# Opening stage: x tiles loaded first, eight staging slots, Q and K of block 0 with the input chunk as the outer loop

**Profile.** How to read it: one execution, slowest core, us unless ns; L and a number is a source line. 1 busy time by engine, 2 the same in 40 slices (tenths; PEclk the granted TensorE clock), 3 DMA queues, 4 the chain that set the end, 5 groups by cost and what they waited for, 6 DMA issues and landing times.

```text
span 694.0 us, 10198 instructions; the slowest of 8 cores (682.0 to 694.0 us)
## 1 busy us (share of the span) xinstructions
PE 554.3 (80%) x3248; PEld 322.1 (46%) x3248; DVE 421.0 (61%) x862; ACT 283.0 (41%) x404; POOL 53.4 (8%) x83
## 2 busy tenths in 40 slices
PE   0023889794888889999998999478699898989897
PEld 0022445452554655566664666244245453535452
DVE  4656523246663675486946458513478797978772
ACT  2004546320662856473444576565114142322421
POOL 3000000010110011011200010000000101010000
PEclk9999889987799999999998999889989999999999
DMA  7869829994554665774681087112404041221120
GB/s 219 237 202 302 263 92 262 300 227 144 193 151 146 244 219 166 238 224 133 181 289 44 34 257 256 61 61 92 128 1 182 1 141 42 95 88 61 66 92 34
DMA packets 31059, 107.04 MB, mean 154 GB/s; under 512 B 4944, under 2 KB 5392, under 8 KB 31008
## 3 DMA queue, kind: packets, MB, share of 16 engines
q1 hardware_dynamic: 28960, 101.20, 45.0%
q0 software_dynamic: 2048, 5.21, 2.8%
HBM read 88.58 MB, written 17.81 MB: 153 GB/s over the span
## 4 chain that ended last, share of the span: by engine, by line
PE 47%; DVE 22%; DMA 16%; issue 7%; ACT 5%; DVEq 1%; SPq 1%; POOL 1%; ACTq 0%; POOLq 0%
PE PD L259 10%; PE PD L341 9%; PE PD L269 5%; PE PD L428 5%; PE PA L428 5%; DMA st<-wmod 5%; PE PA L311 4%; DVE q L616 3%; DVE st L636 2%; PE PT L228 2%; DVE acc L509 2%; DMA gate<-x2d 2%; DVE bst L455 2%; DVE h L485 2%; DMA st<-wq 2%
## 5 line engine op out<-in xcount | busy, mean ns | idle before, releaser
L259 PE MATMUL PD<-h,wt 128*128 128x420 bf16 (+2 forms) x640 | 130.1, 360 | 20.3 <-ACT wt L763 11.0
L259 PEld LDWEIGHTS PD<-h,wt 128*128 128x128 bf16 x640 | 64.5, 104 | 74.7 <-issue 32.6
L269 PE MATMUL PD<-wt,h 128*120 128x512 bf16 (+1 forms) x320 | 78.7, 404 | 0.0
L763 ACT CAST wt<-st 128x1024 bf16<-128x1024 f32 x48 | 49.9, 1045 | 61.5 <-DMA st<-wq 51.6
L509 DVE SCALAR_TENSOR_TENSOR acc<-st,c_s,acc 128x1024 f32<-128x1024 f32 x42 | 53.8, 1281 | 18.9 <-DMA st<-wmod 17.7
L341 PE MATMUL PD<-wt,av 128*128 128x512 bf16 (+1 forms) x272 | 65.2, 397 | 0.0
L897 POOL TENSOR_TENSOR mv<-mv,c_nh 128x1 f32<-128x1 f32 (+1 forms) x34 | 28.0, 824 | 460.6 <-DVE mv L460 460.6
L583 DVE TENSOR_TENSOR xc<-PD,xc 128x512 f32<-128x512 f32 (+1 forms) x34 | 23.3, 689 | 59.9 <-PE PD L341 54.0
L228 PE MATMUL PT<-c_id,xn 128*128 128x128 bf16 (+1 forms) x248 | 20.4, 229 | 48.9 <-DVE xn L469 48.8
L269 PEld LDWEIGHTS PD<-wt,h 128*120 128x120 bf16 (+1 forms) x320 | 43.5, 140 | 29.4 <-issue 6.8
L545 DVE TENSOR_SCALAR k<-PD 128x420 bf16<-128x420 f32 (+1 forms) x40 | 23.9, 600 | 47.5 <-PE PD L259 47.4
(11 more groups left out here) (105 smaller groups left out, 829.6 us busy)
## 6 DMA issues: line engine op xcount, KB each, us to landing
st<-wmod SPq DMA_DIRECT2D x48, 512.0 KB, 5.8
xt<-x_in SPq DMA_DIRECT2D x16, 512.0 KB, 7.5
st<-wk SPq DMA_DIRECT2D x16, 512.0 KB, 7.3
st<-wv SPq DMA_DIRECT2D x16, 512.0 KB, 4.9
xc<-x_in SPq DMA_DIRECT2D x16, 512.0 KB, 5.1
x2d<-xc SPq DMA_DIRECT2D x16, 512.0 KB, 3.2
out<-st SPq DMA_DIRECT2D x16, 512.0 KB, 3.0
xt<-x2d SPq DMA_DIRECT2D x9, 512.0 KB, 5.9
```

Source lines behind the costliest of these rows:

```text
L259: m = t.matmul(out=ps[:, 0:n], lhsT=w[:, 1024 * ct + 128 * ot:1024 * ct + 128 * ot + 128], rhs=hb[b % 3][:, CW * ct + lo:CW * ct + lo + n] ...
L269: mm = t.matmul(out=ps[0:m, 0:512], lhsT=hb[b % 3][:, CW * ct + g0:CW * ct + g0 + m], rhs=wt[2][:, 1024 * ct + 512 * hf:1024 * ct + 512 * ...
L763: a.copy(out=wt[w][:, 1024 * ct:1024 * ct + 1024], in_=st[n % 4][:]).then_inc(a_cast, 1)
```

**Starting point.**

| what | value |
|---|---|
| median of 3 runs | 693.11 us (691.0 to 694.27) |
| profiled execution | 695.59 us, span of its slowest core 694.0 us (cores 682.0 to 694.0) |
| TensorE busy | 554.3 us (80%), granted clock 0.943 on the slowest core |
| VectorE, ScalarE busy | 421.0 us (61%), 283.0 us (41%) |
| TensorE busy in the first 6 of 40 slices, tenths | 0 0 2 3 8 8 |
| GB/s in the first 10 slices of 17.35 us | 219 237 202 302 263 92 262 300 227 144 |
| chain that ended last | PE 47%, DVE 22%, DMA 16%, issue 7%, ACT 5% |
| L509, one modulation pass on VectorE | 42 of 1281 ns |
| L763, one cast on ScalarE | 48 of 1045 ns, 61.5 us idle before them, 51.6 of it ended by the load of wq |

**Reference program.**

```python
mod = (_silu(L0_c) @ L0_wmod).reshape(L0_c.shape[0], 6, 1, -1)
sa, ca, ga, sb, cb, gb = (mod[:, 0], mod[:, 1], ..., mod[:, 5])
ga = (2 * (ga >= 0) - 1) * jnp.maximum(jnp.abs(ga), 0.25)      # gb likewise
h = _layernorm(x, axis=-1) * (1 + ca) + sa
# _L0_attn_ref: q, k, v = h @ Wq.T, h @ Wk.T, h @ Wv.T (8 heads of 128), chunks of 12 queries
# with 24 keys each, relative-position term from position_embeddings @ Wrel.T,
# tanh softcap, softmax, and @ Wpost.T
x = x + ga * _L0_attn_ref(h, ...)
h = _layernorm(x, axis=-1) * (1 + cb) + sb
x = x + gb * _L0_ffn_ref(h, ...)       # out = sigmoid(xr @ Wr) * (relu(xk @ Wk)^2 @ Wv)
```

**Modification.** The first four x tiles are loaded ahead of all staged pieces (tile 3 in `xc[0]`). The first 56 pieces go through eight slots, the four new ones in `wt[3]`, which holds Wpost later. wmod's sa is summed in `gt` instead of `acc`. Q of block 0 and seven of the eight K units of block 0 run with the input chunk `ct` outermost, over eight (seven) PSUM banks. Tile 3 is evicted by ScalarE, tiles 0 to 2 by VectorE. ScalarE casts wv pieces one after each Q eviction of block 1.

```diff
+EARLY = 56
+    stage_buf = [t[:] for t in st] + [wt[3][:, 2048 * i:2048 * i + 2048].bitcast(F32) for i in range(4)]
+    def slot_of(n):
+        return n % 8 if n < EARLY else (n - EARLY) % 4
+    def before_in_slot(n):
+        return n - 8 if n < EARLY else (EARLY - 8 + n - EARLY if n < EARLY + 4 else n - 4)
     def xbuf(n):
+        if n == 3:
+            return xc[0], s_xc[0], 0
...
 (tensor)
         column(1, "sa")
-        for i in range(8):
-            qk_unit("q", 0, i)
-            if i in (2, 4, 6):
-                transposes(3 + i // 2)
+        qp = [pd(("q", 0, i), a_q, i + 1) for i in range(3)]
+        qp += [PA[1][:, 512:1024], PT[:].bitcast(F32), PA[0][:, 0:512], PA[0][:, 512:1024], PA[1][:, 0:512]]
+        def q_first(ct, ots):
+            for ot in ots:
+                m = t.matmul(out=qp[ot][:, 0:BLK[0][1]], lhsT=wt[0][:, 1024 * ct + 128 * ot:1024 * ct + 128 * ot + 128],
+                             rhs=hb[0][:, CW * ct + 12:CW * ct + 12 + BLK[0][1]], start=(ct == 0), stop=(ct == 7))
...
+        for ct in range(3):
+            t.wait_ge(d_h0, ct + 1)
+            t.wait_ge(a_h0, ct + 1)
+            t.wait_ge(a_cast, USE_NO["wq"] + ct + 1)
+            q_first(ct, range(4))
+        t.wait_ge(d_h0, 8)
+        t.wait_ge(a_h0, 8)
+        for ct in range(3):
+            q_first(ct, range(4, 7))
+        t.wait_ge(a_h0, 9)
+        for ct in range(3):
+            q_first(ct, range(7, 8))
+        for ct in range(3, 8):
+            t.wait_ge(a_cast, USE_NO["wq"] + ct + 1)
+            q_first(ct, range(8))
+        kp = [pd(("k", 0, i), d_k, i + 1) for i in range(3)]
+        kp += [PA[0][:, 0:512], PA[0][:, 512:1024], PA[1][:, 0:512], PA[1][:, 512:1024]]
+        for ct in range(8):
+            t.wait_ge(a_cast, USE_NO["wk"] + ct + 1)
+            for ot in range(7):
+                if ct == 0 and ot >= 3:
+                    t.wait_ge(a_q, (6, 7, 8, 4)[ot - 3])
+                m = t.matmul(out=kp[ot][:, 0:BLK[0][1] + 12], ...)
...
+            if ct in (0, 2, 4):
+                transposes(4 + ct // 2)
+        qk_unit("k", 0, 7)
         for i in range(8):
             qk_unit("q", 1, i)
-        for i in range(16):
-            qk_unit("k", i // 8, i % 8)
+        for i in range(8):
+            qk_unit("k", 1, i)
 (vector)
         norm(0)
+        mod("ca", 0)
         stats(2)
         norm(1)
-        mod("ca", 0)
+        mod("ca", 1)
+        stats(3)
         norm(2)
-        for ct in range(1, 8):
+        mod("ca", 2)
+        norm(3)
+        for ct in range(3, 8):
             mod("ca", ct)
-        stats(3)
-        norm(3)
         column(0, "ca")
         for ct in range(8):
             mod("sa", ct)
         column(1, "sa")
-        for n in range(4):
-            evict(n)
+        v.wait_ge(d_col, 2)
+        v.wait_ge(p_tr, 4)
+        for ct in range(8):
+            for n in (0, 1, 2):
+                i = h0_evict(n, ct)
+            i.then_inc(d_h0, 1)
         v.wait_ge(s_ld["tm"], 16)
-        for n in (4, 5, 6):
-            stats(n)
-            norm(n)
-            evict(n)
+        stats(4)
+        stats(5)
+        norm(4)
+        stats(6)
+        norm(5)
+        evict(4)
+        norm(6)
+        evict(5)
+        evict(6)
 (scalar)
+        cast("wq", 0)
+        a.wait_ge(d_col, 2)
+        a.wait_ge(p_tr, 4)
         for ct in range(8):
+            h0_evict(3, ct, 0).then_inc(a_h0, 1)
+            if ct in (2, 5):
+                cast("wq", (ct + 1) // 3)
+        for ct in range(8):
+            i = h0_evict(3, ct, 1)
+        i.then_inc(a_h0, 1)
+        for ct in range(3, 8):
             cast("wq", ct)
         for i in range(8):
             q_evict(0, i)
             cast("wk", i)
         for i in range(8):
             q_evict(1, i)
-            if i >= 4:
-                cast("wv", i - 4)
-        for i in range(4, 8):
             cast("wv", i)
 (sync)
         load_x(2)
-        for n in range(8):
+        load_x(3)
+        for n in range(24):
             stage(n)
-        load_x(3)
-        for n in range(8, 16):
-            stage(n)
-        for n in range(16, 24):
-            stage(n)
-        const("tm", cTM, tm_in)
         load_x(4)
         load_x(5)
+        for n in range(24, 28):
+            stage(n)
         load_x(6)
-        for n in range(24, 32):
+        const("tm", cTM, tm_in)
+        for n in range(28, 32):
             stage(n)
```

More of the change, by code:

```diff
@@ L134, in build_program @@
     s_ld = {n: sem("ld_" + n) for n in ("c", "pds", "id", "pos", "mask", "tm", "mur", "muk")}
-    s_st = [sem(f"st_full{i}") for i in range(4)]
+    s_st = [sem(f"st_full{i}") for i in range(8)]
     s_xt = [sem(f"xt_full{i}") for i in range(3)]
@@ L155, in build_program @@
     a_re, a_ka, a_th = sem("act_relu"), sem("act_ka"), sem("act_tanh_r")
+    d_h0, a_h0 = sem("dv_h0"), sem("act_h0")
     g_pow, g_z = sem("pool_pow"), sem("pool_zero")
@@ L160, in h3, with fill_of @@
         return buf[:].rearrange("p (c w) -> p c w", c=8)[:, :, a:a + n]
+    stage_buf = [t[:] for t in st] + [wt[3][:, 2048 * i:2048 * i + 2048].bitcast(F32) for i in range(4)]
+    def slot_of(n):
+        return n % 8 if n < EARLY else (n - EARLY) % 4
+    def fill_of(n):
+        return n // 8 + 1 if n < EARLY else EARLY // 8 + (n - EARLY) // 4 + 1
+    def before_in_slot(n):
+        return n - 8 if n < EARLY else (EARLY - 8 + n - EARLY if n < EARLY + 4 else n - 4)
     def xbuf(n):
+        if n == 3:
+            return xc[0], s_xc[0], 0
         if n < NTILE:
-            return xt[n % 3], s_xt[n % 3], n // 3
+            return (xt[n], s_xt[n], 0) if n < 3 else (xt[(n - 4) % 3], s_xt[(n - 4) % 3], (n - 4) // 3 + 1)
         t = n - NTILE
         if t // 3 % 2 == 0:
-            return xt[t % 3], s_xt[t % 3], len([m for m in range(NTILE) if m % 3 == t % 3]) + t // 6
+            return xt[t % 3], s_xt[t % 3], (6, 5, 5)[t % 3] + t // 6
         return (gt, acc, xc[1])[t % 3], s_xf[t % 3], t // 6
@@ L223, in transposes @@
             if n >= 4:
-                t.wait_ge(d_he, n if n > 4 else 1)
+                t.wait_ge(*((d_he, n - 4) if n > 4 else (a_q, 5)))
             if n == 0:
@@ L236, in column @@
             ps = pd(("col", i), d_col, i + 1)
+            sums = gt if name == "sa" else acc
             for j in range(8):
-                m = t.matmul(out=ps[:, j:j + 1], lhsT=acc[:, 128 * j:128 * j + 128], rhs=c1F[:, 0:1],
+                m = t.matmul(out=ps[:, j:j + 1], lhsT=sums[:, 128 * j:128 * j + 128], rhs=c1F[:, 0:1],
                              start=True, stop=True)
@@ L250, in qk_unit @@
             bn = BLK[b][1]
-            if ot == 0:
-                t.wait_ge(d_he, LN_HI[b])
+            if ot == 0 and b:
+                t.wait_ge(d_he, LN_HI[b] - 4)
                 t.wait_ge(a_cast, USE_NO["w" + kind] + 8)
@@ L304, in scores @@
                 t.wait_ge(a_ln, gn)
-            else:
-                t.wait_ge(d_he, 4)
             for h in range(H):
@@ L359, in tensor @@
         column(1, "sa")
-        for i in range(8):
-            qk_unit("q", 0, i)
-            if i in (2, 4, 6):
-                transposes(3 + i // 2)
+        qp = [pd(("q", 0, i), a_q, i + 1) for i in range(3)]
[4 more added lines that the diff above has]
+                             rhs=hb[0][:, CW * ct + 12:CW * ct + 12 + BLK[0][1]], start=(ct == 0), stop=(ct == 7))
+                BANK[("q", 0, ot)] = qp[ot]
+                if ct == 7:
+                    m.then_inc(p_q, 1)
+        for ct in range(3):
[20 more added lines that the diff above has]
+                    t.wait_ge(a_q, (6, 7, 8, 4)[ot - 3])
+                m = t.matmul(out=kp[ot][:, 0:BLK[0][1] + 12],
+                             lhsT=wt[1][:, 1024 * ct + 128 * ot:1024 * ct + 128 * ot + 128],
+                             rhs=hb[0][:, CW * ct:CW * ct + BLK[0][1] + 12], start=(ct == 0), stop=(ct == 7))
+                BANK[("k", 0, ot)] = kp[ot]
+                if ct == 7:
+                    m.then_inc(p_k, 1)
+            if ct in (0, 2, 4):
+                transposes(4 + ct // 2)
+        qk_unit("k", 0, 7)
         for i in range(8):
             qk_unit("q", 1, i)
-        for i in range(16):
-            qk_unit("k", i // 8, i % 8)
+        for i in range(8):
+            qk_unit("k", 1, i)
         relk()
@@ L470, in norm, with h0_evict @@
                             scalar2=mv[n % 3][0:r, 3:4], op0=ALU.subtract, op1=ALU.mult).then_inc(d_xn, 1)
+        def h0_evict(n, ct):
+            b, at, lo, m = ln_dests(n)[0]
+            return v.tensor_scalar(out=hb[b % 3][:, CW * ct + at:CW * ct + at + m], in0=pt_of(n)[:, 128 * ct + lo:128 * ct + lo + m],
+                      scalar1=col["ca"][:, ct:ct + 1], scalar2=col["sa"][:, ct:ct + 1], op0=ALU.mult, op1=ALU.add)
         def evict(n):
@@ L474, in evict @@
             v.wait_ge(p_tr, n + 1)
-            if n in (0, NTILE):
-                v.wait_ge(d_col, 2 if n == 0 else 4)
+            if n == NTILE:
+                v.wait_ge(d_col, 4)
```

(53 more changed lines are left out.)

**Effect.** Faster: a run takes 1.5% less time than it did.

The changed kernel takes 682.42 us (median of 4 runs, 681.62 to 685.01), the kernel before 692.91 us beside it. The ratio is 0.9852, 95% interval 0.9822 to 0.9883: faster, by less than half of what was forecast. All ratios here leave out the executions in which the cores of one die were slower at a lower granted clock, while the medians count them.

A forecast was written before the change was run, and what follows sets the result against it. The opening was held back by loads waiting for four staging slots and a late TensorE, with the chain running to the gate. The gate was to end 24 us earlier, 23 us taken off: 670 us, range 661 to 682.

The forecast's parts named there:

- the starting point: Gate's end before the change, taken as 166.65 us; forecast to come near 142 us, 24 us earlier.
- The start of the columns: VectorE's 16 modulation passes, about 20.5 us, with norms, statistics and column steps, were to end the shifts near 50 us.
- The load rate: Opening loads: 55 tiles of 0.52 MB at 290 GB/s, landing by about 101 us, so rel weights hardly delay.
- K of block 0 near 81 us: TensorE's K units of block 0 were to end near 81 us, paced by eight Q evictions with casts.
- From K to the gate: Block 1's Q and K to 105.5 us, V's end near 132 us, gate's end near 142 us.
- The loads of ga: The gate rows were to land near 122 us, ahead of V's end near 132 us.
- Behind the gate: What follows the gate was taken as unchanged, so most of the 24 us stays; 23 us taken off.
- The strongest way to a slower kernel: Opening: DMA at most 219 GB/s, TensorE 0.31 us a matmul; attention up to 5 us later, 698 us; slower: chance 0.03.

The follow-up runs named there:

- both orders: Changed kernel with block 0's eight Q evictions ahead of the wk casts, and wv casts ahead of block 1's Q evictions with wrel casts between: 676.9 us, ratio 0.9704.

**Why the prediction was too large.**

It forecast 670 us and 23 us of gain; 10.5 us came. The direction and the mechanism (loads kept going, TensorE started earlier) held. The main miss is the K stage of block 0, which ended 10 us later than forecast; the starting point was mis-sized too, and less of the gain at the gate may have reached the end than was assumed.

- **What brought the gain.** The eight staging slots, together with the reordered work. The changed kernel with four slots had its gate ready at 160.8 us (mean over cores), exactly as before, and took 1.0072 of the time before; with eight slots it is 146.3 us and 0.9852. The old kernel with eight slots and nothing else reached 156.4 us and 0.9894. Neither half gives the whole: with four slots the reordered work waits for loads, and with eight slots the old order waits for VectorE's statistics and evictions. With the loops of Q and K of block 0 turned back alone the kernel took 686.0 us, so the chunk-outer form accounts for about 3.5 us.
- **The start of the columns: right.** The shift columns were forecast for about 50 us; they came at 50.5. Q of block 0 was to end near 65 and ended at 66.7.
- **The load rate: half right.** It was to be 290 GB/s up to about 101 us. From 20 to 80 us it was 307 to 320, but 120 in 80:100, and the first six slices (102 us) have a mean of 261. With that hole closed by earlier casts the gate came 2.4 us earlier.
- **The step that failed: K of block 0 near 81 us.** The forecast had K paced by the eight Q evictions with casts and done 16 us after Q, so the K matmuls had to run beside those evictions. They can't: Q with the input chunk outermost holds all eight PSUM banks (the memory that TensorE adds up in; an eviction copies a unit out and frees its bank) until its end, the K loop needs seven of them for its first chunk, and the last comes free with the last eviction, at about 76.4 us. TensorE stood nearly idle from 66.7 to 76.5 us, and then had 51 of the 56 looped K matmuls, three sets of transposes and the eighth unit still ahead: the loop ended at 89.0 us and the eighth unit at about 91. K was done 24.4 us after Q instead of 16. With the evictions ahead of the casts K started 4.5 us earlier and was done 2.8 us earlier, and the gate moved 2.1 us: the cast between two evictions is a part of the delay. The rest, the banks and the K matmuls left behind them, is read from the waits in the timeline; no run freed the banks earlier.
- **From K to the gate.** The relative keys started at 114.1 us instead of 107, and V of block 0 ended at 139.8 instead of 132. The gate ended only 4.3 us later than forecast (146.3 against 142), because the forecast set 9.75 us behind V, counted from the start of a modulation pass that was in the way before; now 6.6 us stand there. This error made up for a part of the other.
- **Half speed after the wait.** In the changed kernel the granted clock of the slowest core was 0.99 in 60:70 us and 0.50, the 1.2 GHz level, in 70:80, where TensorE was busy for 4.8 of 10 us. In 80:100 it was 1.00 again, the 2.4 GHz level. An estimate of the cost is half of the 3.5 us that K ran at the lower level, 1.7 us. The forecast had no term for this; the kernel before had such a stretch too (0.74 in 80:100 us). The page "TensorE: Matmul & The Clock Gate" of the Trainium skill (section "Wait — 56ns, not 53.3ns?") puts back-to-back matmuls at their columns over 1.2 GHz when cold and over 2.4 GHz plus about 2.5 ns when warm. From this an estimate is 0.36 us for 432 columns cold, and 24.5 us for 72 matmuls of 432 columns and 64 of 420 warm. The trace agrees: three of 432 columns took 1.08 us from 78.04, and those 136 took 24.5 us, from 89.61 to 114.11.
- **The starting point was mis-sized.** The 166.65 us from which the gain was counted was the gate's end on the slowest core of one execution; the mean over the cores was 160.8. That is 5.85 us that the mean core did not have to give. So the forecast of 24.65 us splits into 14.5 that came, 5.85 from the starting point and 4.3 from K, net of the shorter stretch behind V.
- **The loads of ga: late, but not in the way.** They were forecast for 122 us, and the last ga pass ended at 135.0 (median), because ScalarE had the wv casts behind Q evictions that waited for TensorE, and the wrel loads waited for the casts (DMA share 0.38 in 80:100 us). With those casts moved into the idle stretch the last pass ended 8.4 us earlier, yet the gate only 2.4 us.
- **Behind the gate.** From 14.5 us at the gate, 11.4 arrived at the mean span (687.5 to 676.1) of the profiled executions. The stretch behind the gate took 526.7 us before and 529.8 after, but six other kernels with the same work there took 525.5 to 529.1, and three further executions of the changed kernel had mean spans 1.2 to 2.4 us shorter than the profiled one. So most of this may be scatter from execution to execution; whether a part is a real cost (mean granted clock 0.944 before, 0.936 after) stays open. Differences of 2 us at the gate, each between two single executions, are to be read with the same care.

The strongest way to a slower kernel was named as loads stuck at 219 GB/s and block 0's matmuls at 0.31 us each, which would take back 15 us. The loads did not stick. The pace came about: the 128 matmuls of Q and K of block 0 took 39 us on the slowest core (52.1 to 91.1), 0.30 each, though by the wait for banks and not by the casts. The gain outlived it, since with the loads going Q started 15.4 us earlier (52.09 against 67.52 us).

**What to carry to other kernels.**

Before letting a stage overlap the next one, list the PSUM banks: a chunk-outer loop frees all its banks at the end, so the next loop with the same banks gets going only behind the whole list of evictions (here 9.8 us of nearly idle TensorE), and what stands between two evictions (here a cast) delays it too. When an early stage has two limits of like size, loads and the order of compute, price the change with each limit alone; here the reordered work alone made the kernel 0.7% slower, the slots alone 1.1% faster, and both together 1.5%. And count a gain from the mean over the cores, not from the slowest core of one execution.

**What the runs showed of the hardware.**

With eight slots small transfers mostly landed later than with four, and how fast the loads beside them moved does not account for it. The 43.8 KB writes of the relative term took, from issue to landing (medians on four cores, in the 30 us around them):

| kernel | landing, us | GB/s beside | TensorE's wait for them, us, eight cores |
|---|---|---|---|
| changed, eight slots | 7.2 to 8.4 | 262 to 272 | 5.2 to 6.8 |
| before, eight slots | 7.9 to 8.2 | 196 to 201 | 5.3 to 7.8 |
| changed, four slots | 5.5 to 6.8 | 231 to 299 | 2.9 to 4.7 |
| wv casts early, ga loads mostly done | 5.3 to 6.5 | 136 to 146 | 2.3 to 4.4 |
| both orders, ga loads partly done | 6.5 to 7.6 | 193 to 226 | 4.0 to 7.9 |
| before, four slots | 6.2 to 8.4 | 237 to 269 | in two waits, none over 4.2 |

TensorE's wait separates the first two kernels from the next two, the landing times less so: those of the kernel before, with four slots, overlap both groups. So the eight slots probably take back about 2 us of what they bring; how many loads were queued at each moment was not measured. The page "DMA: Bandwidth & Descriptors" of the Trainium skill (section "Queues, rings and completion order") says that each DMA engine takes turns between queues a packet at a time; these runs show the longer landing, not that mechanism.
